# First attention block of an eight-core Swin and convolution network: another order for its opening loads and weight work

## The edit

The relative table's load is issued first by ScalarE, ahead of the q, k, v weights. The eight copies into `rel_raw` are split: four rows are issued by SyncE, four by GpSimd (each queue with its own semaphore). The image load of quads 1 to 4 is split, so that quad 1's comes right after quad 0's. The head mask moves to the group of loads that ScalarE's first key copy waits for, and that copy waits no longer for all other weights; the other loads swap their issuing engines. VectorE clears the query and key tiles, normalises quad 0 and folds the q, k, v weights before it clears the probability and value tiles. In step -1 the value copy comes ahead of quad 1's statistics. Only kind 0 of the bias is copied before quad 0's bias add; the three masked kinds and the MLP fold come in step 0, after the statistics, and the MLP fold's matmul comes after quad 0's scores.

```diff
--- before.py
+++ after.py
@@ -126,6 +126,7 @@
         self.rel = sb("rel", [P, 4, HEADS, SLOT])
 
         self.loaded, self.table_loaded, self.rel_loaded = sem("loaded"), sem("table_loaded"), sem("rel_loaded")
+        self.lower_rel_loaded = sem("lower_rel_loaded")
         self.zeroed, self.cleared, self.unreverse_done = sem("zeroed"), sem("cleared"), sem("unreverse_done")
         self.beta1_done, self.beta2_done, self.rel_ordered = sem("beta1_done"), sem("beta2_done"), sem("rel_ordered")
         self.folded = sem("folded")
@@ -134,9 +135,10 @@
         self.qkv_parts = [
             (self.wqkv[0:C, :], w["qkv_w"]), (self.beta_row[:, 0, C:C + 1], w["beta1"]),
             (self.bias_in[C:C + 1, HIDDEN:], w["qkv_b"]), (self.gamma[:, 0:1], w["gamma1"]),
+            (self.head_mask[:, :], w["head_mask"]),
         ]
         self.parts = [
-            (self.head_mask[:, :], w["head_mask"]), (self.w1[0:C, :], w["w1"]),
+            (self.w1[0:C, :], w["w1"]),
             (self.bias_in[C:C + 1, 0:HIDDEN], w["b1"]), (self.beta_row[:, 1, C:C + 1], w["beta2"]),
             (self.mask[:, :, :], w["mask"]), (self.gamma[:, 1:2], w["gamma2"]),
             (self.wproj[0:C, :], w["proj_w"]), (self.w2[:, :, :], w["w2"].rearrange("(j p) c -> p j c", p=P)),
@@ -160,15 +162,15 @@
         for dst, src in parts:
             eng.dma_start(dst, src).then_inc(self.loaded, DMA)
 
-    def load_rel(self, eng):
+    def load_rel(self, eng, rows, rel_loaded):
 
         window = self.shape.window
         eng.wait_ge(self.zeroed, 2)
         eng.wait_ge(self.table_loaded, DMA)
-        for y in range(window):
+        for y in rows:
             eng.dma_start(self.rel_raw[y * window:(y + 1) * window, :, 0:self.shape.tokens],
                           self.table[:, :, y:y + window, :].rearrange("x h a b -> x h (a b)")
-                          ).then_inc(self.rel_loaded, DMA)
+                          ).then_inc(rel_loaded, DMA)
 
     def clear(self, pool):
 
@@ -194,10 +196,12 @@
         pe.matmul(bank2[0:C + 1, 0:HIDDEN], self.beta_row[:, 1, :], self.w1[0:C, :], start=True, stop=True
                   ).then_inc(self.beta2_done, 1)
 
-    def order_rel(self, pe, bank):
+    def order_rel(self, pe, bank, rows_of_sp):
 
         pe.wait_ge(self.unreverse_done, 1)
-        pe.wait_ge(self.rel_loaded, DMA * self.shape.window)
+        pe.wait_ge(self.rel_loaded, DMA * rows_of_sp)
+        if rows_of_sp < self.shape.window:
+            pe.wait_ge(self.lower_rel_loaded, DMA * (self.shape.window - rows_of_sp))
         pe.matmul(bank[:, 0:HEADS * SLOT], self.unreverse[:, :, :].rearrange("q i n -> q (i n)"),
                   self.rel_raw[:, :, :].rearrange("q h n -> q (h n)"), start=True, stop=True
                   ).then_inc(self.rel_ordered, 1)
@@ -216,6 +220,20 @@
         dve.tensor_tensor(self.w1[C:C + 1, :], bank2[C:C + 1, 0:HIDDEN], self.bias_in[C:C + 1, 0:HIDDEN], ALU.add)
         dve.tensor_scalar(self.w1[0:C, :], self.w1[0:C, :], self.gamma[:, 1:2], None, ALU.mult
                           ).then_inc(self.folded, 1)
+
+    def take_rel(self, dve, bank):
+
+        dve.wait_ge(self.rel_ordered, 1)
+        dve.tensor_copy(self.rel[:, 0, :, :], bank[:, 0:HEADS * SLOT].rearrange("q (h n) -> q h n", h=HEADS)
+                        ).then_inc(self.folded, 1)
+
+    def mask_rel(self, dve):
+
+        dve.wait_ge(self.loaded, DMA * len(self.parts))
+        for kind in range(1, 4):
+            last = dve.tensor_tensor(self.rel[:, kind, :, :], self.rel[:, 0, :, :],
+                                     self.mask[:, kind - 1:kind, :].to_broadcast([P, HEADS, SLOT]), ALU.add)
+        last.then_inc(self.folded, 1)
 
     def add_masks(self, dve, bank):
 
@@ -280,11 +298,15 @@
             last = eng.memset(pad[...], 1.0)
         last.then_inc(self.pads_done, 1)
 
+    def pad_queries(self, eng):
+        for pad in (self.q_t, self.k_t):
+            last = eng.memset(pad[...], 0.0)
+        last.then_inc(self.pads_done, 1)
+
     def pad_zeros(self, eng):
-        for pads in ((self.q_t, self.k_t), (*self.prob, *self.v_pair)):
-            for pad in pads:
-                last = eng.memset(pad[...], 0.0)
-            last.then_inc(self.pads_done, 1)
+        for pad in (*self.prob, *self.v_pair):
+            last = eng.memset(pad[...], 0.0)
+        last.then_inc(self.pads_done, 1)
 
     def pad_sums(self, eng):
 
@@ -366,7 +388,8 @@
     proj_ps, mlp_ps, x_ps = by_channel(proj_bank), by_channel(mlp_bank), by_channel(x_bank)
 
 
-    LOADS = [(0, 1), (1, 5), (5, QUADS)]
+    LOADS = [(0, 1), (1, 2), (2, 5), (5, QUADS)]
+    REL_ROWS_OF_SP = 4
     x_loaded = [sem(f"x_loaded{i}") for i in range(len(LOADS))] if not from_image else None
 
 
@@ -402,11 +425,12 @@
 
         if not from_image:
             load_x(0)
+            load_x(1)
             weights.load_qkv(sp, weights.qkv_parts[0::2])
-            weights.load(sp, weights.parts[0::2])
-            load_x(1)
-            weights.load_rel(sp)
-            for n in range(2, len(LOADS)):
+            weights.load(sp, weights.parts[1::2])
+            load_x(2)
+            weights.load_rel(sp, range(0, REL_ROWS_OF_SP), weights.rel_loaded)
+            for n in range(3, len(LOADS)):
                 load_x(n)
         later.load(sp)
         if not to_image:
@@ -552,7 +576,7 @@
             if i == 0:
                 pe.wait_ge(xn2_t_copied, j + 1)
                 if j == 0 and not from_image:
-                    pe.wait_ge(weights.folded, 3)
+                    pe.wait_ge(weights.folded, 4)
             elif i == 1:
                 if j + 2 <= FINAL:
                     pe.wait_ge(s_added, SLOTS * (j + 2) + 1)
@@ -633,10 +657,11 @@
             if k == -1:
                 before.wait_for_units(pe, GROUP + 4)
                 if not from_image:
-                    weights.order_rel(pe, banks[4])
-                    weights.fold_beta2(pe, banks[6])
+                    weights.order_rel(pe, banks[4], REL_ROWS_OF_SP)
             if after:
                 score(k + 1)
+            if k == -1 and not from_image:
+                weights.fold_beta2(pe, banks[6])
             if k == -1 and from_image:
 
                 pe.matmul(o_bank[:, :], ones[:, 0:P], ones[:, :], start=True, stop=True)
@@ -688,7 +713,7 @@
                 act.wait_ge(pads_done, 2)
             if j == 0 and not from_image:
 
-                act.wait_ge(weights.loaded, DMA * len(weights.parts))
+                act.wait_ge(weights.qkv_loaded, DMA * len(weights.qkv_parts))
 
             for e in range(2):
                 last = act.activation(k_t[0:C, e, 0:n], by_token(k_bank, n)[0:C], ACT.Copy,
@@ -761,9 +786,9 @@
                     prob_t_copy(k + 1, s)
 
         if not from_image:
+            weights.load_table(act)
             weights.load_qkv(act, weights.qkv_parts[1::2])
-            weights.load_table(act)
-            weights.load(act, weights.parts[1::2])
+            weights.load(act, weights.parts[0::2])
         swin_steps(shape, step)
 
     @block.gpsimd
@@ -796,7 +821,7 @@
         def normalise1(j):
 
             n = shape.tiles(j)
-            if from_image and j < EARLY:
+            if j < (EARLY if from_image else 1):
                 return
             pool.wait_ge(rstd_done, j + 1)
             if j > 0:
@@ -831,6 +856,8 @@
                     subtract_max(k, s)
             if norms_at(k):
                 inverse_roots(k)
+            if k == -2 and not from_image:
+                weights.load_rel(pool, range(REL_ROWS_OF_SP, WS), weights.lower_rel_loaded)
             if further:
                 normalise1(k + 2)
             if k == 1:
@@ -983,8 +1010,14 @@
                 for s in range(1, SLOTS):
                     add_bias(k, s)
                     find_max(k, s)
+            if k == -1 and not from_image:
+                v_copy(0)
             if norms_at(k) and (k > -2 or from_image):
                 norm_stats(k)
+            if k == 0 and not from_image:
+                weights.mask_rel(dve)
+                weights.fold2(dve, banks[6])
+                dve.wait_ge(weights.folded, 4)
             if k == -2:
                 before.add(dve, 0)
             if k == -1:
@@ -993,7 +1026,7 @@
                 normalise1(k + 2)
             if placed and to_image:
                 place_y(k - 3)
-            if after:
+            if after and (k > -1 or from_image):
                 v_copy(k + 1)
             if earlier and k < QUADS:
                 finish(k - 2)
@@ -1006,12 +1039,10 @@
             if here:
                 attention_out(k)
             if k == -1 and not from_image:
-                weights.add_masks(dve, banks[4])
+                weights.take_rel(dve, banks[4])
                 dve.wait_ge(weights.folded, 2)
             if after:
                 add_bias(k + 1, 0)
-            if k == -1 and not from_image:
-                weights.fold2(dve, banks[6])
             if k == MASKS_AT:
```

(9 more changed lines are left out.)

## The program it belongs to

```python
def _L0_conv_ref(x, ...):                                  # x: 16 x 56 x 56 x 96
    xn = _ln(x, norm1_gamma, norm1_beta)                   # rolled by -4, cut into 8x8 windows (N = 64)
    qkv = xw @ qkv_w + qkv_b                               # q, k, v of 6 heads of 16
    attn = jnp.einsum('bhnd,bhmd->bhnm', q * scale, k)
    attn = attn + rel_bias_table[REL_IDX]                  # relative bias: table of 15 x 15 x 6
    attn = attn + ATTN_MASK                                # only windows at the right and lower edge
    out = softmax(attn) @ v                                # then @ proj_w + proj_b, rolled back
    x1 = shortcut + out
    h = gelu(_ln(x1, norm2_gamma, norm2_beta) @ mlp_w1 + mlp_b1)
    return x1 + h @ mlp_w2 + mlp_b2
```

## Where the time went without the edit

| | us |
|---|---|
| time, median of 3 | 507.67 (479.29 to 551.96) |
| time of the profiled execution | 479.35 |
| its span, slowest core | 477.6 |
| spans of the 8 cores | 474.6 to 477.6 |
| busy, TensorE / VectorE / ScalarE / GpSimd | 450.9 / 356.5 / 313.4 / 286.9 |

### Its profile

The page is one execution under the profiler, slowest core; times in us unless marked ns, Lnnn a source line. Parts: engine busy times, 40 slices in busy tenths (PEclk is TensorE's granted clock), DMA queues, the critical chain, the costliest instruction groups (busy, mean ns, idle before and its releaser), DMA issues.

```text
span 477.6 us, 15694 instructions; the slowest of 8 cores (474.6 to 477.6 us)
## 1 busy us (share of the span) xinstructions
PE 450.9 (94%) x6459; PEld 317.6 (67%) x6459; DVE 356.5 (75%) x1254; ACT 313.4 (66%) x540; POOL 286.9 (60%) x413
## 2 busy tenths in 40 slices
PE   6689999999997999998999988999999999999996
PEld 4366677676774677645344466878777787877774
DVE  7878778887767777524546899888888888888762
ACT  1367777878774678564263456777777777778871
POOL 5568688855643643228077469777777777766331
PEclk9999999999997999999999999999999999999999
DMA  5513800000000000026052000000000000000000
GB/s 126 145 13 93 175 7 3 1 2 3 1 3 2 2 1 3 2 51 162 1 145 69 1 3 1 15 15 15 15 15 16 14 15 15 14 15 15 15 14 25
DMA packets 15322, 14.93 MB, mean 31 GB/s; under 512 B 10160, under 2 KB 14036, under 8 KB 14932
## 3 DMA queue, kind: packets, MB, share of 16 engines
q1 hardware_dynamic: 11884, 11.08, 9.1%
q0 software_dynamic: 1536, 2.50, 2.1%
q10 hardware_dynamic: 1832, 0.37, 0.5%
HBM read 6.38 MB, written 2.41 MB: 18 GB/s over the span
## 4 chain that ended last, share of the span: by engine, by line
PE 78%; DVE 9%; POOL 5%; issue 3%; ACT 2%; DMA 1%; SPq 1%; ACTq 0%; POOLq 0%; DVEq 0%
PE bank L567 14%; PE bank L577 12%; PE bank L522 7%; PE bank L512 7%; PE bank L425 6%; PE bank L499 5%; PE bank L487 4%; PE bank L470 4%; PE bank L543 4%; PE bank L477 4%; PE bank L1592 3%; PE bank L1187 2%; PE bank L534 2%; POOL last_rstd L774 1%; SPq L169 1%
## 5 line engine op out<-in xcount | busy, mean ns | idle before, releaser
L782 POOL TENSOR_TENSOR first_prob<-first_prob,first_row_max 128x512 f32<-128x512 f32 (+1 forms) x39 | 38.6, 993 | 42.1 <-DVE first_row_max L936 41.8
L782 POOL TENSOR_TENSOR last_prob<-last_prob,last_row_max 128x392 f32<-128x392 f32 x48 | 40.6, 850 | 23.4 <-DVE last_row_max L936 23.4
L774 POOL TENSOR_TENSOR last_rstd<-last_moments,minus_half 98x8 f32<-98x8 f32 (+1 forms) x19 | 27.7, 1457 | 36.9 <-DVE last_moments L882 36.9
L774 POOL TENSOR_TENSOR first_rstd<-first_moments,minus_half 128x8 f32<-128x8 f32 (+2 forms) x17 | 22.2, 1308 | 34.7 <-DVE first_moments L882 34.7
L567 PE MATMUL bank<-last_xn_t,last_w 128*128 128x392 f32 x96 | 41.0, 516 | 1.2 <-ACT last_xn_t L675 1.2
L805 POOL TENSOR_SCALAR last_xn<-last_x_all,last_moments,last_rstd 98x96 f32<-98x96 f32 x56 | 39.9, 722 | 1.5
L1701 POOL DMA_DIRECT2D conv_down<-conv_front x48 | 23.8, 504 | 26.6 <-ACT conv_front L1212 26.3
L567 PE MATMUL bank<-first_xn_t,first_w 128*128 128x512 f32 (+1 forms) x78 | 38.6, 586 | 1.0 <-ACT first_xn_t L675 1.0
L577 PE MATMUL bank<-last_w,last_hid_t 128*98 128x96 f32 x384 | 36.9, 253 | 0.0
L577 PEld LDWEIGHTS bank<-last_w,last_hid_t 128*98 128x98 f32 x384 | 34.6, 167 | 1.8 <-issue 0.2
L675 ACT ACTIVATE last_prob_t<-bank 128x392 f32<-128x392 f32 x48 | 22.2, 502 | 19.6 <-PE bank L512 19.6
(11 more groups left out here) (227 smaller groups left out, 1181.1 us busy)
## 6 DMA issues: line engine op xcount, KB each, us to landing
conv_down<-conv_front SPq DMA_DIRECT2D x48, 50.8 KB, 2.4
conv_down<-conv_front POOLq DMA_DIRECT2D x48, 50.8 KB, 2.2
conv_w_hyper<-L_Wh SPq DMA_DIRECT2D x2, 1188.0 KB, 11.7
y<-last_y SPq DMA_DIRECT2D x16, 147.0 KB
first_x_all<-x SPq DMA_DIRECT2D x1, 1392.0 KB, 7.9
first_x_all<-x SPq DMA_DIRECT2D x1, 768.0 KB, 7.9
first_w<-L_w ACTq DMA_DIRECT2D x2, 144.0 KB
last_w<-L_w SPq DMA_DIRECT2D x2, 144.0 KB
```

What stands on the lines that cost most here:

```text
L774: last = pool.tensor_tensor(rstd[:, norms, 0:n], moments[:, 5, norms, 0:n], minus_half[0:TOKENS, norms, 0:n], ALU.pow)
L782: pool.tensor_tensor(logits, logits, row_max[:, s, 0:2 * n].unsqueeze(2).to_broadcast([P, 2 * n, N]), ALU.subtract).then_inc(sub_done, 1)
```

## Expected

Up to quad 0's first bias add the relative table, not an engine, was taken to bound the kernel. 479.35 - 0.7 (key(1) sooner) - 0.2 (GpSimd less behind) = 478.4 us; range 475.8 to 480.8 us.

## On the chip

The kernel now needs 0.6% more time.

| | before | changed |
|---|---|---|
| time, median, us | 479.29 | 481.49 (481.22 to 482.5) |
| ratio, 95% interval | | 1.006 (1.0043 to 1.0077) |
| time of the profiled execution, us | 479.35 | 482.48 |
| its span, slowest core, us | 477.6 | 480.6 |
| spans of the 8 cores, us | 474.6 to 477.6 | 475.5 to 480.6 |

The kernel became 0.6% slower, about 2.8 us: the means are 481.81 us changed and 478.99 us before, where two disturbed executions of the five (507.67 and 551.96 us) are left out.

What follows compares the result with a forecast made beforehand.

Steps and rivals of the forecast that it cites:

- The copies would land near 11 to 12 us: Relative table's eight copies, start of kernel: table starts some 2.3 us sooner, each queue has half; last landing 11 to 12, was 15.32 us.
- The value copy ahead of the statistics costs its own 1.46 us: Step -1: the copy delays quad 1's statistics, so GpSimd's norm starts near 17 us (was 15.78) and ends near 19.6 us.
- Quad 1's key matmul would start 0.7 us sooner, at 20.8 us: key(1) on TensorE, after transposes and ScalarE's copy: 20.8 us instead of 21.53 us; everything later shifts by the same amount.
- The masks and the MLP fold cost next to nothing in step 0: VectorE, step 0: 2.5 us of moved work meets 2.30 us of idle time before the reciprocal, so costs next to nothing.
- the sum: Whole kernel: 479.35 us less 0.7 us, less 0.2 us recovered while GpSimd is less behind, gives 478.4 us.
- The way to a slower kernel that the prediction named: GpSimd's copy issuing delays inverse roots and norm; step 0's moved 2.5 us meets quad 1's value copy: about 480.5 us.

## Review

### Why the prediction was wrong

The forecast was 478.4 us, 1 us less than before, in a range of 475.8 to 480.8 us. Measured were 481.49 us, 0.6% (about 2.8 us) more than before.

**The main cause.** Two paths lead to quad 1's key matmul, and the change lengthened both. One is the statistics of quad 1, put behind quad 0's value copy, so that they wait for TensorE's values; GpSimd's norm of quad 1 then starts at 18.75 us instead of 14.72 us (means of 8 cores). The other is the half of the relative table's copies that GpSimd issues: a 1,392 KB image load goes out beside them, and they need a median of 7.6 us to land on the slowest core (mean of 8 cores 5.7 us). With the statistics put back first alone the kernel stayed at 1.0057 of the kernel before, with the large load held back until the copies have landed alone at 1.0044, both within the interval of the change itself (1.0043 to 1.0077), and with both at 0.9981 (interval 0.9968 to 0.9995). Each path alone is enough to keep the loss, and with both shortened it is gone.

**The copies would land near 11 to 12 us: the step that failed.** They landed at 18.03 us on the profiled core. I halved the issuing, and that part held: GpSimd issued its four in 2.50 us. But it began only at 8.43 us, because the issuing stands behind quad 0's inverse root, and that waited for quad 0's images, which the table's load had delayed (first used at 5.74 us there, 3.15 us before). And I kept the landing of about 2 us that was seen before, when the large image load was issued behind the last copy (at 14.00 us). The same change lets SyncE issue that load at 9.15 us. With it held back, a copy of 12 KB landed in a median of 2.9 us on the slowest core (mean of 8 cores 3.9 us), and the last had landed by 12.8 to 13.9 us on the 8 cores: that leaves 1 to 2 us of the miss to the late start and to other loads then under way (not separated), and the rest to the large load. The Trainium skill, page DMA: Bandwidth & Descriptors, section "Issuing engines are not separate DMA queues", says that transfers issued by different engines run on the same 16 DMA engines and interleave, and that a second issuer saves only issue time. The trace agrees: issue time per queue fell from 6.37 us for eight copies to 3.06 and 2.50 us for four, and the landing grew.

**The value copy ahead of the statistics costs its own 1.46 us: the second step that failed.** The norm of quad 1 was to start near 17 us and end near 19.6 us (15.78 + 1.46 + 2.69 us gives 19.9 us); on the profiled core it started at 19.26 us and ended at 21.97 us. What moved ahead was not only 1.46 us of copying but also the wait in it: VectorE works in order, and the copy cannot start before TensorE has made the values (14.97 us there). The statistics went from 12.99 us to 16.46 us, 3.5 us. TensorE's values were themselves later than before, by about 1 us on the mean at quad 0's transposes (10.87 us against 9.75 us). Its first weight matmul started at 6.64 instead of 6.03 us on the mean; it now waits for the head mask too, and quad 1's images are loaded ahead of the weights, and no run separates the two. With only the statistics put back first, the norm started at 16.29 us on the mean: of the 4.0 us that it was late, the order on VectorE was 2.5 us.

**Quad 1's key matmul would start 0.7 us sooner, at 20.8 us.** It started at 24.77 us on the profiled core, 23.32 us on the mean (21.00 us before). In the kernel with both paths shortened it starts at 20.43 us on the mean, 0.6 us sooner than before. That is near the estimate, but by luck: it is a kernel without the value copy ahead of the statistics, which the forecast had counted.

**The masks and the MLP fold cost next to nothing in step 0.** This held in the changed kernel, where VectorE idles 0.55 to 2.66 us before the reciprocal on every core while it waits for TensorE. It does not hold once TensorE is earlier: with both paths shortened VectorE has no idle time there on four of 8 cores, and the reciprocal starts 1.2 to 1.6 us after TensorE is done. What this costs the time no run isolates; the time is still 0.9 us below that of before.

**TensorE's clock was not in the sum.** The granted clock of the slowest core, before (first) and changed (second; columns: stretch us and its length, PE busy and its instructions, granted clock, DMA share, GB/s):

```profile
18.00:24.00 6.00, 3.31 (x34) 0.85 0.53 153
24.00:30.00 6.00, 5.87 (x116) 0.86 0.13 18
```

```profile
18.00:24.00 6.00, 5.83 (x56) 0.50 0.11 14
24.00:30.00 6.00, 5.32 (x30) 0.65 0.12 17
```

TensorE idled 2.22 us for the copies before 18.17 us, and from 18 to 24 us it ran at half its clock, 1.2 instead of 2.4 GHz. The ordering matmul took 1.61 us instead of 0.88, the scores 2.00 instead of 1.12, the MLP fold's matmul 1.60 instead of 0.89: 2.3 us together, on the path of this core. On the other seven the ordering matmul still took 0.88 us and the low clock came later: from 24 to 30 us the granted clock is 0.64 on the mean of 8 cores, 0.88 before, and 0.94 with both paths shortened. On the mean core the part from quad 1's key matmul to the first reciprocal grew from 7.59 to 8.14 us. I did not hold the clock up in a run of its own, so its share of the 2.8 us is read from these rows and is not isolated; nor is that of the head mask or of quad 1's images.

**The way to a slower kernel that the prediction named**, 480.5 us, put the loss on GpSimd's time for issuing and on the masks. GpSimd was occupied for 2.50 us with four copies, but it had 7.17 us without work after them; the side was right, the reason was not, and 480.5 us was 1 us below the median.

### What to carry to other kernels

When an instruction is moved ahead of another on an in-order engine, its wait moves with it: charge the later of the two with the time at which the moved one's input is ready, not with its duration. When small urgent transfers and a large one are reordered, ask which of them will be under way at the same time; here holding the large load back until the small copies had landed counted only after the other path of equal length was shortened, so test such pairs together before dropping either. With several cores look at the slowest: one edit cut the mean core's span by 0.9 us and the time not at all.

### What the runs showed of the hardware

- Four copies of 12 KB issued by GpSimd took 2.50 us to issue and landed a median of 7.6 us after issue beside a 1,392 KB load on the slowest core, 2.9 us without it (means of 8 cores: 5.7 and 3.9 us; 2.6 us where they went out later and the load behind them). In the changed kernel the last of them landed at 18.03 us on that core, about when the load did (9.15 + 8.5 = 17.65 us).
- The table's load (22.5 KB, with inner runs of 8 values, 32 bytes) issued together with quad 0's 192 KB of images delayed these: their first use came at a mean of 4.46 us instead of 3.23 us, up to 5.74 us on one core. Behind the weights instead it was 3.29 us.
- The same program's cores differ in how long the copies take: with the statistics first the median was 4.4 to 7.1 us over the 8 cores of one execution, and the ordering matmul started between 15.71 and 18.41 us.
